# Two attention heads side by side on the 64-row halves of TensorE's array

## The diff under test

- The two heads of a pair now lie in rows 0 to 48 and 64 to 112 of the query and key tiles: 48 rows of q and k parts, and in the second pass the row of the maximum against a row of ones. No rows of zeros remain, and the instructions that cleared the key tiles are gone. Each product of a first or second pass is still one matmul per head, now with one 64-row half of the array.
- The first pass goes by items: one item is a piece of scores for both heads of a pair, in two adjacent PSUM banks of four (two slots). VectorE reduces a piece off the diagonal for both heads in one instruction; a diagonal piece still takes one per head. There are two transposes of maxima a quad instead of four.
- The second pass goes by halves of the queries: 12 steps a quad (4 blocks of keys for the first half, 8 for the second), each at most 512 wide. Its ring still has three banks; a pair waits for the exponential two heads back. The value products lag two steps, use one PSUM bank instead of two, and three buffers of probabilities instead of two; GpSimd masks two heads in one instruction.
- Loads of a quad become 24 transfers of 16 rows instead of 6 of 32 and 12 of 16. The loops over quads are written out.

```diff
-        KEYED, SCORE, ATT = 0, 3, 6
-        STEPS = 4 * NB
-        BLOCKS = (0, 4, 1, 5, 2, 6, 3, 7)
+        SCORE, KEYED, ATT = 0, 4, 7
...
+        NPAIR = 2
+
+        ITEMS = []
+        for q in range(QUADS):
+            for g in range(NPAIR):
+                for k in range(NPIECE):
+                    if k == 2 and (q or g):
+                        ITEMS.append(("turn", q - 1 + g, 1 - g, 0))
+                    ITEMS.append(("piece", q, g, k))
+        ITEMS.append(("turn", QUADS - 1, 1, 0))
+        FIRST_OF = [ITEMS.index(("piece", q, 0, 0)) for q in range(QUADS)]
+        TURN_AT = {(q, g): n for n, (kind, q, g, _) in enumerate(ITEMS) if kind == "turn"}
+
+
+        STEPS = [(0, i) for i in range(4)] + [(1, i) for i in (0, 4, 1, 5, 2, 6, 3, 7)]
+        NSTEP = len(STEPS)
+        LAG = 2
+
+        def width(s):
+            half, i = STEPS[s]
+            return CH - max(0, i - 4 * half) * P
+
+        DIAGONAL = [i >= 4 * half for half, i in STEPS]
+        MASKS_BEFORE = [NPAIR * sum(DIAGONAL[:s]) for s in range(NSTEP + 1)]
+        NMASK = MASKS_BEFORE[NSTEP]
+        LAST_STEP = (3, NSTEP - 1)
+
+
+        AHEAD = 5
+
...
+                for g in range(NPAIR):
+                    for hh in range(2):
+                        f = 64 * u + 32 * g + DH * hh
+                        for n, part in enumerate((0, 1, 0)):
+                            r = HALF * hh + DH * n
+                            sp.dma_start(qst[a][g][r:r + DH, :].bitcast(F32).rearrange("r (u t) -> r u t", u=2),
+                                         qk_d[part, 0, bass.ds(2 * b, 2), bass.ds(f, DH), :]
+                                         .rearrange("u r t -> r u t")).then_inc(q_loaded[a], 16)
+                        for n, part in enumerate((0, 0, 1)):
+                            r = HALF * hh + DH * n
+                            sp.dma_start(kst[a][g][r:r + DH, :].bitcast(F32).rearrange("r (u t) -> r u t", u=2),
+                                         qk_d[part, 1, bass.ds(2 * b, 2), bass.ds(f, DH), :]
+                                         .rearrange("u r t -> r u t")).then_inc(k_loaded[a], 16)
...
+            def load_negmax(sp, q, a, g):
+                sp.wait_ge(max_ready, TURN_AT[q, g] + 1)
+                for hh in range(2):
+                    r = HALF * hh + ROWS
+                    sp.dma_start(qst[a][g][r:r + 1, :].bitcast(F32),
+                                 negmax[NB * hh:NB * hh + NB, g, :].bitcast(F32)).then_inc(negmax_loaded[g], 16)
+
+            def pe_item(pe, n):
+                kind, q, g, k = ITEMS[n]
+                a, bank = q % 3, SCORE + 2 * (n % 2)
+                if kind == "piece" and g == 0 and k == 0:
+                    pe.wait_ge(q_loaded[a], 16 * 12 * (q // 3 + 1))
+                    pe.wait_ge(k_loaded[a], 16 * (12 * (q // 3 + 1) + 4))
+                if n > 1:
+                    pe.wait_ge(max_ready, n - 1)
                 if kind == "turn":
-                    if later(2 * q + h // 2):
-                        dve.wait_ge(negmax_loaded[h % 2], 16 * (2 * q + h // 2))
-                    dve.tensor_scalar(negmax[:, h % 2, :], ps[0:NB, bank, 0:P], -1.0, None, ALU.mult)\
+                    pe.wait_ge(row_max_ready, NPAIR * q + g + 1)
+                    pe.transpose(ps[0:2 * NB, bank, 0:P], part_max[:, g, 0:2 * NB],
+                                 ident[:]).then_inc(score_ready, 1)
+                    return
+                i, t0, keys, _ = PIECES[k]
+                cols = max(keys, 256)
+                for hh in range(2):
+                    rows = slice(HALF * hh, HALF * hh + ROWS)
+                    ins = pe.matmul(ps[:, bank + hh, 0:cols], qst[a][g][rows, i * P:(i + 1) * P],
+                                    kst[a][g][rows, t0:t0 + cols], start=True, stop=True)
+                ins.then_inc(score_ready, 1)
+
+            def dve_item(dve, n):
+                kind, q, g, k = ITEMS[n]
+                slot, bank = n % 2, SCORE + 2 * (n % 2)
+                dve.wait_ge(score_ready, n + 1)
+                if kind == "turn":
+                    if q:
+                        dve.wait_ge(negmax_loaded[g], 32 * q)
+                    dve.tensor_scalar(negmax[:, g, :], ps[0:2 * NB, bank, 0:P], -1.0, None, ALU.mult)\
                        .then_inc(max_ready, 1)
                     return
-                i, _, keys, _, diagonal = PIECES[k]
-                to = m[:, i:i + 1] if i < 4 or not diagonal else m[:, 4 + i:5 + i]
+                i, _, keys, diagonal = PIECES[k]
+                column, step = (i, NB) if i < 4 or not diagonal else (2 * NB + i - 4, 4)
                 if diagonal:
-                    dve.sem_inc(dve_passed)
-                    dve.tensor_tensor_reduce(junk[:, ring, 0:keys], ps[:, bank, 0:keys], causal_s[:, CH - keys:CH],
-                                             1.0, -3e38, ALU.add, ALU.max, to).then_inc(max_ready, 1)
+                    for hh in range(2):
+                        ins = dve.tensor_tensor_reduce(junk[:, 2 * slot + hh, 0:keys], ps[:, bank + hh, 0:keys],
+                                                       causal_s[:, CH - keys:CH], 1.0, -3e38, ALU.add, ALU.max,
+                                                       part_max[:, g, column + step * hh:column + step * hh + 1])
                 else:
-                    dve.tensor_reduce(to, ps[:, bank, 0:keys], AX.X, ALU.max).then_inc(max_ready, 1)
-                if k == NP - 1:
-                    dve.wait_ge(max_ready, s + 1)
-                    dve.tensor_tensor(m[:, 4:8], m[:, 4:8], m[:, 8:12], ALU.max).then_inc(row_max_ready, 1)
+                    ins = dve.tensor_reduce(part_max[:, g, i:i + NB + 1:NB], ps[:, bank:bank + 2, 0:keys],
+                                            AX.X, ALU.max)
+                ins.then_inc(max_ready, 1)
+
...
+                    def keyed(q, s, g):
+                        a, (half, i) = q % 3, STEPS[s]
+                        if s == 0:
+                            pe.wait_ge(negmax_loaded[g], 32 * (q + 1))
+                        at = NSTEP * 4 * q + 4 * s + 2 * g
+                        if at > 1:
+                            pe.wait_ge(prob_ready, at - 1)
+                        w = width(s)
+                        cols = max(w, 256)
+                        s0 = CH * (half + 1) - cols
+                        for hh in range(2):
+                            rows = slice(HALF * hh, HALF * hh + ROWS + 1)
+                            pe.matmul(ps[:, KEYED + (at + hh) % 3, 0:cols], kst[a][g][rows, i * P:(i + 1) * P],
+                                      qst[a][g][rows, s0:s0 + cols], start=True, stop=True).then_inc(keyed_ready, 1)
+
+                    def values(q, s):
+                        a, (half, i) = q % 3, STEPS[s]
+                        if s == 0:
+                            pe.wait_ge(vq_loaded[a], 16 * (q // 3 + 1))
+                        pe.wait_ge(prob_ready, 4 * (NSTEP * q + s + 1))
+                        if DIAGONAL[s]:
+                            pe.wait_ge(masked_ready, NMASK * q + MASKS_BEFORE[s + 1])
+                        first = i == 0
+                        if first and 2 * q + half:
+
+                            pe.wait_ge(att_ready, 2 * q + half)
+                        for h in range(4):
+                            ins = pe.matmul(ps[32 * h:32 * h + 32, ATT, CH - width(s):CH], vq[a][:, i, h, :],
+                                            prob[:, s % 3, h, 0:width(s)], start=first, stop=(s in LAST_STEP),
+                                            tile_position=(0, 32 * h))
+                        ins.then_inc(pv_ready, 1)
+
+                    for q in range(QUADS):
+                        cuts = items_after(q)
+                        for s in range(NSTEP):
+                            if q == QUADS - 1 and s == 6:
+                                pe.wait_ge(max_ready, len(ITEMS))
+                            for g in range(NPAIR):
+                                keyed(q, s, g)
+                                for n in range(cuts[NPAIR * s + g], cuts[NPAIR * s + g + 1]):
+                                    pe_item(pe, n)
+                            if s >= LAG:
+                                values(q, s - LAG)
+                            elif q:
+                                values(q - 1, NSTEP + s - LAG)
+                    for s in range(NSTEP - LAG, NSTEP):
+                        values(QUADS - 1, s)
...
+                    def exponential(q, s, h):
+                        if h == 0 and NSTEP * q + s > 2:
+                            act.wait_ge(pv_ready, NSTEP * q + s - 2)
+                        w = width(s)
+                        skip = max(w, 256) - w
+                        at = 4 * (NSTEP * q + s) + h
+                        act.wait_ge(keyed_ready, at + 1)
+                        act.activation(prob[:, s % 3, h, 0:w], ps[:, KEYED + at % 3, skip:skip + w], ACT.Exp, scale=SCALE)\
```

(153 more changed lines are left out.)

151 lines of the change are left out of this document (40 added, 111 removed).

## The computation

```python
x = x + 0.5 * ffn(layernorm(x), W1, W2, W3)
x = x + attn(layernorm(x), Wq, bq, Wk, bk, Wv, bv, Wo, bo)
x = x + 0.5 * ffn(layernorm(x), W1, W2, W3)

# attn, B=4, S=1024, H=16 heads, D=16
q, k = rope(x @ Wq + bq), rope(x @ Wk + bk)
scores = einsum('bshd,bthd->bhst', q, k) / sqrt(D)
attn = softmax(where(causal, -inf, scores), axis=-1)
out = einsum('bhst,bthd->bshd', attn, v).reshape(B, S, E) @ Wo + bo
```

## Baseline

| | before |
|---|---|
| time, median of 3 runs | 1332.43 us (1331.84 to 1336.34) |
| the profiled execution's span | 1330.6 us |
| TensorE matmul (PE) busy | 1227.3 us, 92% |
| TensorE weight load (PEld) busy | 884.2 us, 66% |
| VectorE (DVE) busy | 837.8 us, 63% |
| ScalarE (ACT) busy | 586.1 us, 44% |
| GpSimd (POOL) busy | 517.5 us, 39% |

### Profiler output for the unedited kernel

How to read it: one execution, slowest core, us unless ns; L and a number is a source line. 1 busy time by engine, 2 the same in 40 slices (tenths; PEclk the granted TensorE clock), 3 DMA queues, 4 the chain that set the end, 5 groups by cost and what they waited for, 6 DMA issues and landing times. The chain is left out here.

```text
span 1330.6 us, 26776 instructions
## 1 busy us (share of the span) xinstructions
PE 1227.3 (92%) x6992; PEld 884.2 (66%) x6992; DVE 837.8 (63%) x2229; ACT 586.1 (44%) x1200; POOL 517.5 (39%) x1057
## 2 busy tenths in 40 slices
PE   5899999999975999999999999999978999999998
PEld 4787887887874555555555455555535888888887
DVE  6567666766656877777777777777713445434441
ACT  4233333333321266666656556666644223333322
POOL 2464565555454122222222222222233355444433
PEclk9999999999996699999999989989978999999999
DMA  5013403312337112322222222232021212122000
GB/s 178 20 45 127 143 32 110 142 62 80 126 127 223 35 39 74 73 73 74 72 72 73 72 74 73 73 73 73 10 71 44 64 32 63 63 63 63 32 16 16
DMA packets 85657, 98.94 MB, mean 74 GB/s; under 512 B 16428, under 2 KB 52012, under 8 KB 85576
## 3 DMA queue, kind: packets, MB, share of 16 engines
q1 hardware_dynamic: 85576, 98.08, 24.5%
HBM read 59.48 MB, written 38.03 MB: 73 GB/s over the span
## 5 line engine op out<-in xcount | busy, mean ns | idle before, releaser
L1101 ACT ACTIVATE prob<-ps 128x512 f32<-128x512 f32 (+5 forms) x768 | 327.7, 501 | 209.3 <-PE ps L1035 208.0
L556 DVE CUSTOM_DVE_ANT_0 junk<-ps,causal_s 128x256 f32<-128x256 f32 (+3 forms) x512 | 253.1, 504 | 96.8 <-PE ps L535 88.2
L1035 PE MATMUL ps<-qst,kst 97*128 97x512 f32 (+9 forms) x768 | 291.4, 397 | 11.6 <-ACT prob L1101 8.2
L1168 POOL TENSOR_SCALAR_AFFINE_SELECT prob<-prob 128x128 f32<-128x128 f32 x512 | 148.7, 292 | 392.5 <-ACT prob L1101 387.2
L535 PE MATMUL ps<-kst,qst 96*128 96x512 f32 (+2 forms) x768 | 279.5, 387 | 17.9 <-DVE part_max L556 6.4
L1035 PEld LDWEIGHTS ps<-qst,kst 97*128 97x128 f32 (+1 forms) x768 | 146.5, 193 | 167.3 <-ACT prob L1101 128.2
L267 POOL TENSOR_TENSOR hl<-hid,hh 128x512 fp32r<-128x512 f32 x128 | 167.8, 1321 | 221.2 <-ACT hh L221 220.2
L183 PE MATMUL ps<-xh,w_h 128*128 128x512 f32 x512 | 206.2, 403 | 12.4 <-DVE hid L245 8.7
L184 PE MATMUL ps<-xl,w_h 128*128 128x512 f32 x512 | 204.5, 399 | 0.0
L185 PE MATMUL ps<-xh,w_l 128*128 128x512 f32 x512 | 204.2, 399 | 0.0
L535 PEld LDWEIGHTS ps<-kst,qst 96*128 96x128 f32 x768 | 151.9, 200 | 61.8 <-DVE part_max L556 23.2
(11 more groups left out here) (101 smaller groups left out, 1446.2 us busy)
## 6 DMA issues: line engine op xcount, KB each, us to landing
qst<-qk_scratch SPq DMA_DIRECT2D x96, 128.0 KB, 2.8
kst<-qk_scratch SPq DMA_DIRECT2D x192, 64.0 KB
qk_scratch<-rope_h SPq DMA_DIRECT2D x32, 256.0 KB, 2.1
qk_scratch<-rope_l SPq DMA_DIRECT2D x32, 256.0 KB, 2.0
v_scratch<-vaug SPq DMA_DIRECT2D x8, 1024.0 KB, 4.5
vq<-v_scratch SPq DMA_DIRECT2D x16, 512.0 KB, 4.2
xin<-x SPq DMA_DIRECT2D x8, 512.0 KB, 3.9
x_scratch<-xo SPq DMA_DIRECT2D x8, 512.0 KB, 3.3
```

The costliest lines, as they stand in the source:

```text
L556: dve.tensor_tensor_reduce(junk[:, ring, 0:keys], ps[:, bank, 0:keys], causal_s[:, CH - keys:CH], 1.0, -3e38, ALU.add, ALU.max, to).then_i ...
L1035: pe.matmul(ps[:, KEYED + at % 3, 0:cols], lhs, qst[a][h // 2][0:rows_used, s0:s0 + cols], start=True, stop=True).then_inc(keyed_ready, 1)
L1101: act.activation(prob[:, 4 * (step % 2) + h, b * cols:(b + 1) * cols], ps[:, KEYED + at % 3, skip:skip + cols], ACT.Exp, scale=SCALE)\
L1168: pool.affine_select(out=block_, in_=block_, compare_op=ALU.is_ge, fill=0.0, base=0, pattern=[[1, P]], channel_multiplier=-1).then_inc(mas ...
```

## On the chip

New time over old: 1.1354, so slower.

| | before | changed |
|---|---|---|
| time, median of 3 runs | 1332.43 us | 1518.11 us (1502.65 to 1520.27) |
| ratio to before, 95% interval | | 1.1354 (1.1276 to 1.1432) |
| span of the profiled execution | 1330.6 us | 1516.4 us |
| granted TensorE clock, mean of the span | 0.964 | 0.763 |

The account below looks back on a forecast made before the run. TensorE was taken to set the pace; its sum falling to 28.3 us a quad, plus waits, gave 30 instead of 34.6. Saving 4.6 us over some 15.5 quads, 71 us, gave 1262 us predicted, range 1212 to 1318.

Parts of the forecast that it names:

- The two row halves run side by side: First and second pass on TensorE: paired matmuls overlap as value matmuls do, so passes fall to about 9.1 and 8.8 us.
- 4.7 value matmuls at a time: Value matmuls before: 1536 of 505 ns keep TensorE busy only 166.3 us, so 4.7 run at a time.
- TensorE's sum falls from 46.1 to 28.3 us a group, and the group to 30: TensorE busy time a quad: passes 18.2 and 17.5 us fall to about 9.1 and 8.8, values 10.4; quad 34.6 to 30.
- Waits remain and lift 28.3 to 30 us: Attention quad: three pair banks let ScalarE run dry, the single value bank is emptied twice; 30 us taken.
- 71 us faster: Whole kernel: 4.6 us saved a quad over some 15.5 quads, taking 1332 to about 1261 us.
- VectorE near 24 us, ScalarE near 21: Per quad: eight fewer reductions and two fewer transposes bring VectorE from 25.8 us near 24; ScalarE stays near 21.
- The other side: the pairs don't run together, 36 us a group, 1355 us: Attention passes: 96 weight loads of 200 ns go serially, 19 us a quad; coarser slots add waiting; slower had chance 0.12.

Follow-up runs that it names:

- the kernel with that alternation: The kernel before, with its first pass multiplying rows 0 to 31 only (product of the high parts) where it took 96 rows: 1949.75 us, ratio 1.4634.

## Looking back

### Why the prediction was wrong

The forecast was 1262 us (1212 to 1318), faster with a chance of 0.83; measured were 1518.11 us. A group below is the work of four heads, a sixteenth of attention.

**The main cause is TensorE's granted clock.** Between 700 and 800 us it was 0.97 before and is 0.53 in the changed kernel, and the time of a group rose from 33.4 us (undisturbed, at 1.00) to 47.75 us. With the row halves undone and all else of the change kept (a key tile for each head, with zeros in the other head's rows, so that a matmul takes 112 or 114 rows), the clock was back at 1.00, the group took 37.37 us and the kernel 1383.73 us. Within the changed kernel itself, groups that had the full clock for part of their time took 38.97 us (mean clock 0.76) and 40.47 (0.71) for the same work. With the part at 0.50 priced by a group that had 0.50 throughout, 48.5 us, that makes an estimate of 33 us at the full clock. Fourteen groups took 170 us more than before, of the 186 us between the two profiled executions.

**It goes with the matmuls of 48 and 49 rows, not with two of them running at once.** With both heads of a pair in the same half, and so in series but with as few rows, the clock was 0.50 and the kernel took 1650.94 us. With every first-pass matmul issued twice, the second time for nothing, the clock rose to 0.5 to 1.0 from group to group and the kernel fell to 1429.7 us in spite of the added work. That the waits of the new structure alone cost the clock is ruled out: they were all there in the kernel with the row halves undone. Two things are not told apart: that a matmul has few rows, and that it uses one 64-row half of the array; every run of the changed kernel undid or kept both. By which measure of activity the chip decides, the runs do not settle.

The steps of the prediction, one by one:

- *The two row halves run side by side.* Right. (One reason given for it, 4.7 value matmuls at a time, counts too many: they use four column groups, so part of the 4.7 is durations that overlap one after another.) At the full clock a pair of 512 columns took 0.50 us, against 0.73 with the row halves undone, and at the clock of 0.50 the group took 48.5 us against 55.3 in series.
- *TensorE's sum falls from 46.1 to 28.3 us a group, and the group to 30.* This is the step that failed, and for one reason above all: it took durations at the clock of 0.97 and halved those of the two passes, as if the clock stayed. The same sum from the rows of the changed kernel (a sixteenth of 254.4, 201.8 and 273.0 us) is 45.6 us: 15.9 for the second pass and 12.6 for the first, where 9.1 and 8.8 were forecast, and 17.1 for the values, where 10.4 was. The value matmuls, as many and of the same shapes as before, went from 505 to 802 ns. Halving was too much even at the full clock: in a group at 1.00, in the run with only the first pass issued twice, the second pass kept TensorE busy for 11.3 us.
- *Waits remain and lift 28.3 to 30 us.* Too small even at the full clock, where the estimate is 33 us and the one group measured at 1.00, with the first pass issued twice, took 35.78. TensorE stood 0.40 to 0.66 us before the second pair of a step, in a stretch at the full clock, until the exponential had freed a bank. At the full clock, all of the change but the row halves cost 3.9 us a group (37.37 against 33.4); letting each second-pass matmul wait by itself, and not with its pair, gave 1.1 of them back, and where the other 2.8 are spent is open. The row halves give back about 4.4 by the estimate (37.4 to 33). Without any loss of clock the change would have been about level, by the estimate, and not 71 us faster.
- *VectorE near 24 us, ScalarE near 21.* Right: 24.8 and 21.7 us in a group of the changed kernel. Neither sets the 47.75 us.
- *The other side: the pairs don't run together, 36 us a group, 1355 us.* The wrong danger. The pairs did run together, and the time went past that figure because of a quantity that the forecast held fixed.

There was a warning in the profile before. While the first pass of the first group ran alone, until about 450 us, and after it, the windows were:

```profile
core 0: us, PE busy (x) PEld busy (x) DVE busy (x) ACT busy (x) POOL busy (x), PEclk, DMA share, GB/s
430.00:440.00 10.00, 9.71 (x20) 5.08 (x19) 9.57 (x33) 0.00 (x0) 0.00 (x0) 0.50 0.23 85
440.00:450.00 10.00, 9.55 (x20) 4.95 (x20) 9.31 (x34) 0.00 (x0) 0.00 (x0) 0.50 0.01 2
450.00:460.00 10.00, 8.56 (x25) 6.14 (x25) 7.30 (x25) 5.40 (x9) 4.59 (x7) 0.55 0.01 4
460.00:470.00 10.00, 9.93 (x55) 4.92 (x53) 7.65 (x27) 6.57 (x15) 2.63 (x9) 1.00 0.64 169
```

TensorE busy for over 95% of the time, and the clock at 0.50 (PEclk): a high busy share did not go with the full clock in this kernel, even before the change. It rose to 1.00 once the second pass had joined in, with matmuls of 96 to 98 rows, those of 512 columns starting 0.43 us before the next at the clock of 0.50. With both heads of a pair in the same half, 48 and 49 rows at the same step of 0.43 us and the same clock, there with value matmuls in between, did not raise it. The Trainium skill, "TensorE: Matmul & The Clock Gate", section "What's actually happening", says that the clock is set by how busy the array has lately been. The busy share of the profile is not that measure: 95% busy went with 0.50 here and with both heads in one half, and 90% (33.6 of 37.4 us) with 1.00 where the row halves were undone.

### What to carry to other kernels

Where a change gives TensorE less to do, here through fewer rows of the array, do not price it with durations at the clock of before: ask for the granted clock first, and forecast the case at 0.5 beside the case at 1.0. Matmuls that the change leaves alone are the control: if they get slower, look at the clock first. Rows of zeros, which look like waste, were worth 134 us here: with them put back into the changed kernel, the clock came back and the time fell from 1518.11 to 1383.73 us.

### What the runs showed of the hardware

- With matmuls of 48 and 49 rows, the two of a pair in series, the clock stayed at 0.50 with TensorE busy for 52.6 of 55.3 us; the same columns with 112 and 114 rows, many of them zeros, had 1.00 with 33.6 of 37.4 us.
- Issuing the matmuls of the first pass twice made the kernel faster, from 1518.11 to 1429.7 us, with the mean clock of the span at 0.870 to 0.906 instead of 0.763.
- Where matmuls of 32 rows alternate with those of 97 or 98, one starts only 0.73 us after the start of another of 512 columns at the clock of 0.50, where with equal rows it was 0.43; the kernel with that alternation took 1949.75 us, at the clock of 0.50 throughout attention. The Trainium skill, "TensorEngine Tiling (Array Packing)", section "Key Properties", says that a change of the tiling mode drains the engine; these steps agree with it.
